# Two layer normalisations of the full attention stages handed from VectorE to ScalarE

### What is the reference?

```python
hn  = layernorm(layernorm(x)) * ln1_g + ln1_b        # 128 features
q, k, v = hn @ wq + bq, hn @ wk + bk, hn @ wv + bv   # 16 heads of 8
o   = softmax(q k^T / sqrt(8)) v                     # 256 x 256 scores per head
x1  = layernorm(x) + o @ wo + bo
hn2 = layernorm(x1) * ln2_g + ln2_b                  # "router rows"
idx = argmax(hn2 @ gate_w + gate_b)                  # top-1 of 8 experts; the experts run in a later stage
```

### What was edited?

In the full attentions two functions, `offsets` on DVE and `spread_out` on ACT, take the place of the two `normalise` functions. `offsets` is one instruction on 128x2 elements: minus the mean times the reciprocal deviation. `spread_out` is two ACT activations of 128x128 (Identity, with a bias and a scale per row). DVE's `offsets` stand where its `normalise` stood; on ACT the first `spread_out` stands in slot 0 ahead of that slot's exponential, the second in slot 5 ahead of that slot's exponential. Some waits are added so that the small tiles are not overwritten early. The router's half in short, the other half is alike:

```diff
+    def offsets(self, nc, dve, b):
+
+        dve.wait_ge(self.rs_steps.sem, self.rs_steps.after(b))
+        if b >= 1:
+            dve.wait_ge(self.rows_ready.sem, self.rows_ready.after(b - 1))
+        nc.vector.scalar_tensor_tensor(self.shift[:, :], self.mv[:, :, 0:1].rearrange("p t a -> p (t a)"), -1.0,
+                                       self.rs[:, 1, :], ALU.mult, ALU.mult).then_inc(self.shifted.sem, 1)
+
+    def spread_out(self, nc, act, b, r, src):
+
+        act.wait_ge(self.shifted.sem, self.shifted.after(b))
+        act.wait_ge(self.rs_steps.sem, self.rs_steps.after(b))
+        if b >= 2:
+            act.wait_ge(self.scattered.sem, self.scattered.after(b - 2))
+        for t in range(2):
+            ins = nc.scalar.activation(self.rows[:, r, t, 0, 0:D], src(t), ACT.Identity, bias=self.shift[:, t:t + 1],
+                                       scale=self.rs[:, 1, t:t + 1])
         ins.then_inc(self.rows_ready.sem, 1)
...
+                    if u == 0 and alive(i) and run_of(i).kind.full:
+                        if i >= 1:
+                            act.wait_ge(nT_done.sem, nT_done.after(i - 1))
+                        run_of(i).f.spread_out(nc, act, i % SEQS)
                     if u == 1 and alive(i - 4):
                         take_values(i - 4, 0)
...
+                    if u == 5 and routed(i - 5) and run_of(i - 5).kind.full:
+                        run = run_of(i - 5)
+                        act.wait_ge(run.add_steps.sem, run.add_steps.after((i - 5) % SEQS, 1))
+                        run.rt.spread_out(nc, act, (i - 5) % SEQS, (i - 5) % DEEP, lambda k: a1[:, k, :])
                     g, unit = (i - 4, u + 5) if u < 3 else (i - 3, u - 3)
                     if alive(g):
                         exponent(g, unit)
...
                     if u == 0 and alive(i):
-                        normalise(i)
+                        if run_of(i).kind.full:
+                            run_of(i).f.offsets(nc, dve, i % SEQS)
+                        else:
+                            normalise(i)
...
-                    if u == 5 and routed(i - 5):
+                    if u == 5 and routed(i - 5) and run_of(i - 5).kind.full:
+                        routed(i - 5).offsets(nc, dve, (i - 5) % SEQS)
+                    elif u == 5 and routed(i - 5):
                         routed(i - 5).normalise(nc, dve, (i - 5) % SEQS, (i - 5) % DEEP, lambda k: stream(i - 5, k))
```

More of the change, by code:

```diff
@@ L342, in __init__ @@
             self.keep = ph.sb("keep", [P, KEPT, 2])
+            self.shift = ph.sb("shift", [P, 2])
+            self.shifted = ph.count("shifted", 1)
         else:
@@ L403, in rsqrt @@
         stand_apart(pool, self.stat_steps, b)
+        if self.twice and b >= 1:
+            pool.wait_ge(self.n_ready.sem, self.n_ready.after(b - 1))
         ch.begin()
@@ L422, in rsqrt, with spread_out @@
         ch.end()
+    def offsets(self, nc, dve, b):
+        dve.wait_ge(self.rs_steps.sem, self.rs_steps.after(b, 7))
+        if b >= 1:
+            dve.wait_ge(self.n_ready.sem, self.n_ready.after(b - 1))
+        nc.vector.scalar_tensor_tensor(self.shift[:, :], self.mv[:, :, 0:1].rearrange("p t a -> p (t a)"), -1.0,
+                                       self.rs[:, 6, :], ALU.mult, ALU.mult).then_inc(self.shifted.sem, 1)
+    def spread_out(self, nc, act, b):
+        act.wait_ge(self.shifted.sem, self.shifted.after(b))
+        act.wait_ge(self.rs_steps.sem, self.rs_steps.after(b, 7))
+        for t in range(2):
+            ins = nc.scalar.activation(self.c.A[:, 2 * b + t, :], self.c.X[:, 2 * b + t, :], ACT.Identity,
+                                       bias=self.shift[:, t:t + 1], scale=self.rs[:, 6, t:t + 1])
+        ins.then_inc(self.n_ready.sem, 1)
     def normalise(self, nc, dve, b):
@@ L455, in __init__ @@
         self.idx = ph.sb("s_idx", [P, DEEP, 2, 2], I32)
+        self.shift = ph.sb("r_shift", [P, 2])
+        self.shifted = ph.count("r_shifted", 1)
         self.stat_steps = ph.chain("r_stat_steps", 2)
@@ L492, in rsqrt @@
         stand_apart(pool, self.stat_steps, b)
+        if b >= 1:
+            pool.wait_ge(self.rows_ready.sem, self.rows_ready.after(b - 1))
         ch.begin()
@@ L513, in normalise, with offsets @@
                                           ALU.subtract, ALU.mult)
+        ins.then_inc(self.rows_ready.sem, 1)
+    def offsets(self, nc, dve, b):
+        dve.wait_ge(self.rs_steps.sem, self.rs_steps.after(b))
+        if b >= 1:
+            dve.wait_ge(self.rows_ready.sem, self.rows_ready.after(b - 1))
+        nc.vector.scalar_tensor_tensor(self.shift[:, :], self.mv[:, :, 0:1].rearrange("p t a -> p (t a)"), -1.0,
+                                       self.rs[:, 1, :], ALU.mult, ALU.mult).then_inc(self.shifted.sem, 1)
+    def spread_out(self, nc, act, b, r, src):
+        act.wait_ge(self.shifted.sem, self.shifted.after(b))
+        act.wait_ge(self.rs_steps.sem, self.rs_steps.after(b))
+        if b >= 2:
+            act.wait_ge(self.scattered.sem, self.scattered.after(b - 2))
+        for t in range(2):
+            ins = nc.scalar.activation(self.rows[:, r, t, 0, 0:D], src(t), ACT.Identity, bias=self.shift[:, t:t + 1],
+                                       scale=self.rs[:, 1, t:t + 1])
         ins.then_inc(self.rows_ready.sem, 1)
@@ L1079, in add_out @@
                     dve.wait_ge(run.f.rs_steps.sem, run.f.rs_steps.after(s))
+                    if s >= 1:
+                        dve.wait_ge(run.rt.rows_ready.sem, run.rt.rows_ready.after(s - 1))
                     for k in range(2):
```

### Where does the old version spend its time?

How to read it: one execution, slowest core, us unless ns; L and a number is a source line. 1 busy time by engine, 2 the same in 40 slices (tenths; PEclk the granted TensorE clock), 3 DMA queues, 4 the chain that set the end, 5 groups by cost and what they waited for, 6 DMA issues and landing times. The chain is left out here.

```text
span 2396.2 us, 53971 instructions
## 1 busy us (share of the span) xinstructions
PE 1835.7 (77%) x19288; PEld 1375.5 (57%) x19288; DVE 1369.7 (57%) x4022; ACT 1035.2 (43%) x1914; POOL 871.6 (36%) x1185
## 2 busy tenths in 40 slices
PE   0688784939999887874932499995598887699992
PEld 0345444925555454443921499994254454699991
DVE  2799953226666789963256434442478886334445
ACT  0477662415555667752411124442154444234440
POOL 3354522422222345422446433332234443233330
PEclk9799987959999989987955699997699999799996
DMA  6434311234444333411234211111444441111115
GB/s 214 104 91 113 97 28 44 58 78 110 102 103 102 96 105 88 116 36 38 63 107 123 67 49 50 49 50 45 106 116 121 120 115 38 51 48 48 50 48 148
DMA packets 233168, 199.78 MB, mean 83 GB/s; under 512 B 27323, under 2 KB 208699, under 8 KB 232722
## 3 DMA queue, kind: packets, MB, share of 16 engines
q1 hardware_dynamic: 204626, 158.48, 26.2%
q0 software_dynamic: 15232, 31.62, 4.0%
q10 hardware_dynamic: 13056, 6.29, 0.9%
HBM read 107.52 MB, written 93.08 MB: 84 GB/s over the span
## 5 line engine op out<-in xcount | busy, mean ns | idle before, releaser
L889 ACT ACTIVATE prob<-ps 128x1024 f32<-128x1024 f32 (+2 forms) x512 | 454.4, 888 | 332.6 <-PE ps L1192 330.0
L1025 DVE TENSOR_REDUCE m<-ps 128x4 f32<-128x1024 f32 (+1 forms) x384 | 416.7, 1085 | 153.9 <-PE ps L1174 146.1
L1609 POOL DMA_INDIRECT outs<-y,x_in x284 | 271.6, 956 | 546.4 <-DVE y L1543 545.8
L1639 PE MATMUL ps<-xT,ws 128*128 128x128 f32 x2896 | 361.2, 276 | 0.0
L1639 PEld LDWEIGHTS ps<-xT,ws 128*128 128x128 f32 x2896 | 349.4, 193 | 2.4
L1530 DVE TENSOR_TENSOR hidT<-sg,ps 128x512 f32<-128x512 f32 x206 | 141.5, 687 | 335.2 <-ACT sg L1552 335.2
L1655 PE MATMUL ps<-w,hidT 128*128 (+1 forms) x2272 | 300.3, 275 | 1.2 <-DVE hidT L1530 1.2
L1655 PEld LDWEIGHTS ps<-w,hidT 128*128 128x128 f32 x2272 | 276.0, 192 | 1.7 <-issue 1.6
L1552 ACT ACTIVATE sg<-ps 128x512 f32<-128x512 f32 x206 | 123.0, 597 | 336.8 <-PE ps L1639 336.8
L1174 PE MATMUL ps<-k,q 48*128 48x256 bf16 (+2 forms) x2304 | 194.3, 258 | 90.3 <-DVE m L1025 68.9
L1210 PE MATMUL ps<-prob,v 128*32 128x256 f32 (+4 forms) x4608 | 255.1, 342 | 0.4
(11 more groups left out here) (294 smaller groups left out, 2843.3 us busy)
## 6 DMA issues: line engine op xcount, KB each, us to landing
parts<-part SPq DMA_DIRECT2D x128, 192.0 KB
q<-parts SPq DMA_DIRECT2D x128, 192.0 KB, 3.4
k<-parts SPq DMA_DIRECT2D x128, 192.0 KB, 4.4
x_in<-rows SPq DMA_DIRECT2D x284, 66.0 KB, 1.9
parts<-part SPq DMA_DIRECT2D x128, 128.0 KB
parts<-part SPq DMA_DIRECT2D x128, 64.0 KB
w<-in_w SPq DMA_DIRECT2D x16, 432.0 KB, 4.1
A<-outs SPq DMA_DIRECT2D x48, 128.0 KB, 2.7
```

What stands on the lines that cost most here:

```text
L889: nc.scalar.activation(prob[:, unit % 4, :, 0:width], second_ps[:, :, 0:width], ACT.Exp, scale=SCALE).then_inc(exp_done.sem, 1)
L1025: ins = nc.vector.reduce_max(m[:, :, :, u], first_ps[:, :, 0:kind.first_width].rearrange("p h (t k) -> p t h k", t=2), AX)
L1609: nc.gpsimd.indirect_dma_start(out=c.outs[:, :], out_offset=bass.IndirectOffsetOnAxis(ap=x_in[:, i % TURN, D:D + 1].bitcast(I32), axis=0), ...
L1639: ins = nc.tensor.matmul(up[w][:, f * P:(f + 1) * P], weights[:, f * P:(f + 1) * P], xT[:, (i + 1) % 4, :], start=bool(layer), stop=bool(l ...
```

### How fast was the old version?

| what | value |
|---|---|
| measured, median of three | 2389.33 us |
| profiled execution: its own time / its span | 2397.99 us / 2396.2 us |
| busy share of the span | PE 77%, DVE 57%, ACT 43%, POOL 36% |
| one body of full attention (start of slot 0's `mb` cast: 212.00, then 229.20 us) | 17.2 us |
| DVE maximum L1025 in 200 to 320 us | 1216 ns each, idle before 54 of them 11.7 us, of which 11.1 for PE's scores |
| ACT exponential L889 in 200 to 320 us | 1020 ns each, idle before 53 of them 25.9 us, of which 25.6 for PE's scores |
| ACT operations of 128x256 f32 (L937, L904) | 470 and 469 ns each |
| slot 5 of one body | maximum L1025 from 205.33 for 1.19 us; router rows L512 (two) from 206.43 for 0.59; PE's next scores L1174 from 206.59 for 0.39; next maximum from 207.02; ACT exponential from 205.45 for 1.02 |

### Faster or slower?

Slower: a run takes 2.6% more time than it did.

The changed kernel took 2451.61 us (median of four, 2447.38 to 2456.6) against 2391.32 us for the kernel before in the same comparison (2386.4 to 2394.73): a ratio of 1.0255, 95% interval 1.0225 to 1.0284, so 60.3 us slower. The profiled execution has a span of 2452.0 us, 55.8 more than before.

What follows compares the result with a forecast made beforehand. DVE was fullest (83.21 of 90 us) but mostly waiting for PE where relieved; ACT's new wait was to delay PE. 1.6 + 0.3 - 0.4 = 1.5 us per body, 45 us over some 30 bodies: 2434 us, range 2395 to 2468.

Steps and rivals of the forecast that it cites:

- Slot 0: Full attention, slot 0: ACT's exponential waits for DVE's offset and two activations, so PE's next scores slide by 1.6 us per body.
- DVE's relief: Full attention, normalisations taken off DVE: 1.3 us per body less busy time, but only 0.4 us per body counted as gained.
- the holes: DVE between maxima, while PE writes the next scores: normalisation mostly fills waiting time, so only 0.1 us per body gained.
- router normalisations that ran long: DVE's router normalisation, 455 ns in the mean against 295 in the body read: some 0.3 us per body gained.
- Slot 5: Full attention, slot 5: ACT's exponential slides from 205.45 to about 207.3; a later maximum should feel about 0.3 us.
- the 1.5 us per body of the sum: Full-attention body: 1.6 for slot 0 plus 0.3 for slot 5 minus 0.4 for DVE's relief, a net loss.
- The rival way: Full attention: ACT's slack swallows the wait, DVE stays the limit, 1.25 us over 32 bodies come off, 2349 us; faster 0.12.

### Why was the prediction right, and where its sum was off?

The main cause of the 60.3 us is the place that the normalisation of x got on ACT, not the work that ACT got. In each body of full attention (one pass of the pipeline, with eight slots) ACT's exponential of slot 0, for which PE waits, came to stand behind 0.74 us of waiting for an offset that DVE makes only after its maximum of that slot, and behind the 0.88 us of ACT's two activations that use the offset. With all the work moved, but ACT's normalisation of x placed behind that exponential, the time was 2394.1 us, a ratio of 1.0006 (0.999 to 1.0022). A wait at that place is enough for most of the loss: in the kernel before, with ACT made to wait there until DVE had normalised x and no work moved, the time went from 2388.7 to 2445.5 us. No run put the two activations there without the wait, so what they alone would cost is not shown.

- **Slot 0: right.** The prediction gave 1.6 us per body: the exponential waits for DVE's maximum, offset and two activations, PE's next scores for it, and the maximum of slot 2 slides with them. Measured in a body at full clock: that maximum moved from 3.86 to 5.48 us after the body's start, 1.62. That it came so close is in part luck: the two activations took 0.88 us where 0.65 was counted, but they began 1.65 us into the body where 1.75 was counted, and the exponential began 0.10 before their time in the trace ends. The Trainium skill prices one activation better (ScalarE: Activation LUTs, What ACT_TABLE_LOAD costs): from its 186 ns, 93 ns for each of two per-row operands and 0.833 ns per element, 479 ns is an estimate for 128 elements; the trace agrees with 485 ns.
- **DVE's relief: right that nearly nothing comes of it, and even the rest was too much.** 0.4 us per body was counted (0.1 from the holes, 0.3 from router normalisations that ran long). With both normalisations off DVE and ACT's normalisation of x behind the exponential, DVE's busy time per body fell from 16.06 to 14.64 us and the body stayed at 17.11. DVE was over 90% busy in this stage (83.21 of 90 us), but between two maxima it must let PE write new scores, and the normalisations had run in those holes. The Trainium skill (Perfetto Trace Analysis, Optimizing Scalar/DVE Operations) says that offloading to ScalarE may make sense where DVE is saturated. Here the runs do not bear that out for an engine that is 92% busy: no offload, well or badly placed, was faster (ratios from 1.0006 to 1.0266).
- **Slot 5: the term of 0.3 us is not there.** For a later maximum that feels the router rows on ACT 0.3 us per body was counted. ACT waits in slot 5 in the same way, and PE waited 1.53 us for the exponential behind it. The maximum of slot 7 did slide, by 0.63 us over what slot 0 had cost (14.79 us into the body before, 17.04 after). But the body's end does not hang on it: DVE's conversion of the slot numbers ends with POOL's last piece of splitting q and k, and POOL is no later than slot 0 had made it (16.02 us into the body before, 17.64 after). The timeline of the kernel before (body from 941.35), and then of the changed one (body from 964.01):

```profile
956.14 1.21 DVE L1025 TENSOR_REDUCE m<-ps 128x4 f32<-128x1024 f32 x1
...
957.37 1.15 POOL L865 TENSOR_TENSOR part<-rest,part 128x512 bf16<-128x512 f32 x1
957.46 1.09 DVE L655 CAST s_idx_2b<-slot_2b 128x2 int32<-128x2 f32 x1
```

```profile
979.29 0.39 PE L1251 MATMUL ps<-q,k 55*128 55x256 bf16 x4 [1.53 <-ACT prob L933]
...
981.05 1.23 DVE L1077 TENSOR_REDUCE m<-ps 128x4 f32<-128x1024 f32 x1 [0.56 <-PE ps L1233]
...
981.65 1.15 POOL L909 TENSOR_TENSOR part<-rest,part 128x512 bf16<-128x512 f32 x1
...
982.38 0.45 DVE L699 CAST s_idx_2b<-slot_2b 128x2 int32<-128x2 f32 x1
```

  Before, the conversion came 0.09 us after POOL's operation and took 1.09 us; after, it came 0.73 us after it and took 0.45. Both end 0.03 us behind POOL's. With the router rows alone on ACT the kernel took 2395.9 us, ratio 1.0024 (1.0007 to 1.0042), with bodies of 17.1 us. With both normalisations on ACT, but x's behind its exponential, PE waited the same 1.53 us in slot 5 and the body still took 17.11. That POOL is what swallows the delay is read from these rows, and no run changed POOL's work. That this 0.3 and the 0.4 for DVE's relief were both wrong and of opposite sign is why the 1.5 us per body of the sum lies near the 1.62 measured: luck again.
- **The missing term is PE's clock.** The sum had no place for it, and that is most of what lies between 2434 and 2451.6. Two neighbouring bodies of the changed kernel, with the same instructions, took 18.73 us at a granted clock of 1.00 and 20.68 at 0.83: 1.95 us for the clock in one body, more than the 1.62 of the late exponential. The kernel before had some such bodies too (18.12 us at 0.91), so only the surplus counts. From the first to the last start of slot 0 the first full attention grew by 33.5 us (259.6 to 293.1) and the pipeline with the second by 23.7 (526.3 to 550.0), together 57.2. Of the 28 filled bodies the first six of the second full attention, where the exponentials are in part still those of causal sequences, grew by 4.6 us in all (96.3 to 100.9, at a clock of 1.00 in both kernels), not by 1.62 each. With 1.62 us for the other 22 the late exponential makes an estimated 40, near the 45 that were forecast as 1.5 us over some 30 bodies; some 17 us are left for the clock.

The rival way, in which ACT's slack swallows the wait and DVE's 1.25 us per body come off, failed on both counts: neither half of it was seen in any run.

### What carries over to other kernels?

When work goes from one engine to another, look first at what it stands in front of in the new engine's order, and when its input is ready there: a wait of 0.74 us and 0.88 us of work ahead of an exponential that PE waits for cost 1.62 us per body, and the same work behind it cost nothing that could be measured (ratio 1.0006, 0.999 to 1.0022). An engine that is 90% busy need not be the limit: look at what follows each of its instructions, and if the next one waits for another engine anyway, the busy time that you take off may be worth nothing, as it was here. Where PE is made to wait longer, put a term for its granted clock into the sum as well.

### What did the runs show of the hardware beyond what was expected?

The granted clock of PE takes part in the loss. Windows over the slow body that starts at 211.79 and over the quick one that starts at 964.01, both of the changed kernel (busy times as above, then the clock):

```profile
211.79:215.60 3.81, 2.08 (x33) 0.84 (x27) 2.68 (x5) 2.89 (x6) 2.26 (x4) 1.00 0.66 195
215.60:223.40 7.80, 7.80 (x53) 5.22 (x51) 4.84 (x15) 3.92 (x6) 0.00 (x0) 0.56 0.50 127
223.40:232.45 9.05, 6.75 (x90) 3.85 (x90) 6.97 (x16) 7.14 (x13) 6.86 (x13) 1.00 0.00 1
964.01:967.80 3.79, 2.06 (x32) 0.84 (x27) 2.69 (x5) 2.88 (x6) 2.27 (x4) 1.00 0.70 194
967.80:973.40 5.60, 5.02 (x53) 3.53 (x51) 3.81 (x10) 4.22 (x7) 0.00 (x0) 1.00 0.63 160
```

In the slow body PE waited and went on like this:

```profile
215.28 0.39 PE L1251 MATMUL ps<-q,k 55*128 55x256 bf16 x4 [1.54 <-ACT prob L933]
...
217.67 0.61 PE L1233 MATMUL ps<-k,q 48*128 48x256 bf16 x4
```

Right after PE's wait of 1.54 us for the exponential the clock fell in one body to 0.56 in the mean of the stretch, near its lower level of 1.2 GHz, and 53 PE instructions took 7.80 us instead of 5.60; in the other body it stayed at 2.4 GHz after the same wait. The Trainium skill (TensorE: Matmul & The Clock Gate, HAM oscillation) tells how waits that recur between groups of matmuls make PE fall back to the lower clock again and again; the trace agrees in that the fall follows the wait, 0.56 against 1.00. Other runs show the same: with only the wait added, or with x alone on ACT ahead of the exponential, the bodies in the middle of a stage ran at 0.75, and with the same work behind the exponential at 1.00. What decides between two such bodies of one kernel stays open: no run isolated it. Nor does any run tell why the kernel with both normalisations on ACT, in which PE waits in slot 5 as well, kept a higher clock (0.83 in its slow bodies) than that with x alone (0.75).

That DVE's conversion to whole numbers of 128x2 elements took 1.09 us beside POOL's operation and ended with it, where it took 0.45 us when it began later, was not expected either. In the kernel before it took 0.17 us where POOL stood idle beside it (at 1027.02 us). The Trainium skill (SBUF — State Buffer, SBUF: two separate sides) describes a port pair shared by DVE and GpSimd that one operation holds to its end; both ends above, 0.03 us behind POOL's, agree with that, though nothing here shows the port itself.
